# The gain and bias of a sine term as one ScalarE pass instead of parts of a VectorE and a GpSimd pass

### What is the reference?

```python
h = layernorm(x) * (1 + ca) + sa
x = x + ga * linear_attention(h)            # q, k, v, feature map elu + 1, output matrix
h = layernorm(x) * (1 + cb) + sb
hidden = h @ W1 + b1
imag = w_im * sin(theta + 0.1 * hidden)
act = relu(hidden + (cos(theta) * w_re + sin(theta) * w_im) * imag * 0.1)
x = x + gb * (act @ W2 + b2)
```

### What does the change do?

The sum of U and g times sine was one VectorE pass with a scale, and the bias b1 a GpSimd pass after it. Now ScalarE makes `g * sine + b1` in place, as one Identity pass with a scale and a bias right behind the sine, and VectorE adds U. The GpSimd pass is gone, and the relu waits for VectorE instead. `gcoef`, which only VectorE read, is now read by ScalarE, with a semaphore for it. Beside this, the blocks in the slots of ScalarE, VectorE, GpSimd and TensorE stand in another order, and some in a neighbouring slot.

```diff
             def sine(c, f):
                 act.wait_ge(fr_s, c + 1)
                 act.activation(wk[:, f % 4, :], wk[:, f % 4, :], ACT.Sin, scale=SIN_SCALE,
-                               bias=cst[:, c // FC // GPB, 2 * FC + f:2 * FC + f + 1]).then_inc(sn_s, 1)
+                               bias=cst[:, c // FC // GPB, 2 * FC + f:2 * FC + f + 1]).then_inc(sin_s, 1)
+                act.wait_ge(sin_s, c + 1)
+                if c == 0:
+                    act.wait_ge(gcoef_s, 1)
+                act.activation(wk[:, f % 4, :], wk[:, f % 4, :], ACT.Identity, scale=gcoef[:, f:f + 1],
+                               bias=cst[:, c // FC // GPB, FC + f:FC + f + 1]).then_inc(sn_s, 1)
 
             def act_high(c, f, few):
-                act.wait_ge(tb_s, c + 1)
+                act.wait_ge(t_s, c + 1)
...
             def add_sine(c, f):
                 dve.wait_ge(sn_s, c + 1)
-                dve.scalar_tensor_tensor(out=wk[:, f % 4, :], in0=wk[:, f % 4, :], scalar=gcoef[:, f:f + 1],
-                                         in1=U[f % 2][:, :], op0=ALU.mult, op1=ALU.add).then_inc(t_s, 1)
+                dve.tensor_tensor(wk[:, f % 4, :], U[f % 2][:, :], wk[:, f % 4, :], ALU.add).then_inc(t_s, 1)
...
-            def add_bias(c, f):
-                gp.wait_ge(t_s, c + 1)
-                gp.tensor_scalar(wk[:, f % 4, :], wk[:, f % 4, :], 1.0, cst[:, c // FC // GPB, FC + f:FC + f + 1],
-                                 ALU.mult, ALU.add).then_inc(tb_s, 1)
```

More of the change, by code:

```diff
@@ L203, in adaln_block @@
         tr_h, h2_hi_s, h2_lo_s = sem("tr_h"), sem("h2_hi_s"), sem("h2_lo_s")
-        f1_mm, y_s, fr_s, sn_s, t_s, tb_s, ahi_s, alo_s, f2_mm = (
-            sem(n) for n in ("f1_mm", "y_s", "fr_s", "sn_s", "t_s", "tb_s", "ahi_s", "alo_s", "f2_mm"))
-        z_s, y_out = sem("z_s"), sem("y_out")
+        f1_mm, y_s, fr_s, sin_s, sn_s, t_s, ahi_s, alo_s, f2_mm = (
+            sem(n) for n in ("f1_mm", "y_s", "fr_s", "sin_s", "sn_s", "t_s", "ahi_s", "alo_s", "f2_mm"))
+        gcoef_s, z_s, y_out = sem("gcoef_s"), sem("z_s"), sem("y_out")
         y0_mm, y_last = sem("y0_mm"), sem("y_last")
@@ L488, in window @@
                     c = C + f
-                    if f == 3 + late and do_b:
-                        rstd_b(J)
                     if f == 0 and do_a:
                         rstd_a(H)
[L493 to L506, removed]
                     if f == 5 and do_b and do_next(b, g):
                         q_times_ksum(J + 1, b + 1, g)
-                    if f == 6 and do_b and do_next(b, g):
-                        q_scale(J + 1, b + 1, g)
+                    if f == 4 and do_kv:
+                        feature_q(H - 1, b + LEAD - 1 if g == 0 else b + LEAD, 1 - g)
+                    if f == 0 and do_kv:
+                        feature_k(H - 1)
+                    if f == 1 + late and do_b:
+                        rstd_b(J)
+                    if f == 7 and do_b and do_next(b, g):
+                        q_scale(J + 1, b + 1, g)
+                    if f == 7 and not first:
+                        residual(G - 1, *((b, 0) if g else (b - 1, 1)))
+                    if f == 2 and do_b:
+                        post_add(J, bj, gj)
+                    if f == 2 and do_a:
+                        pre_add(H, b + LEAD, g)
             windows(window)
-            add_bias(GROUPS * FC - 1, FC - 1)
             gp.wait_ge(post_s, 2 * GROUPS)
@@ L683, in window @@
                     c = C + f
-                    if f == 1 and do_kv:
-                        exps(H - 1, 0)
                     if f == 6 and g == 0 and not is_last(b):
@@ L689, in window @@
                         negative_part(H - 1, 2)
[L690 to L693, removed]
                     turns(c, f)
@@ L696, in window @@
                         act_high(c - 2, (f - 2) % FC, first and f < 4)
-                    if f == 2 and g == 0 and not is_last(b):
+                    if f == 7 and do_a:
+                        negative_part(H, 0)
+                    if f == 0 and do_kv:
+                        negative_part(H - 1, 3)
+                    if f == 3 and g == 0 and not is_last(b):
                         copy_kx(b + 1)
-                    if f == 6 and do_a:
-                        negative_part(H, 0)
+                    if f == 3 and do_a:
+                        hT_high(H, 0, g)
+                    if f == 1 and do_kv:
+                        exps(H - 1, 0)
                     if f == 3 and do_a:
                         hT_high(H, 1, g)
+                    if f == 5 + late and do_b:
+                        h2_high(J, 1, 1 - g)
+                    if f == 1 and do_kv:
+                        exps(H - 1, 1)
                     if f == late and do_b:
                         copy_qT(J, 0)
+                    if f == 7 and do_a:
+                        negative_part(H, 1)
+                    if f == 5 and g == 0 and not is_last(b):
+                        scale_kx(b + 1)
+                    if f == late and do_b:
+                        copy_qT(J, 1)
                     if f == 4 + late and do_b:
                         h2_high(J, 0, 1 - g)
[L707 to L712, removed]
                     sine(c, f)
[L714 to L717, removed]
             windows(window)
@@ L769, in sine_factors @@
                 link(dve.tensor_tensor(th[:, 0, :], th[:, 10, :], th[:, 11, :], ALU.add))
-                link(dve.scalar_tensor_tensor(out=gcoef[:, :], in0=th[:, 0, :], scalar=0.1, in1=th[:, 2, :],
-                                              op0=ALU.mult, op1=ALU.mult))
+                dve.scalar_tensor_tensor(out=gcoef[:, :], in0=th[:, 0, :], scalar=0.1, in1=th[:, 2, :],
+                                         op0=ALU.mult, op1=ALU.mult).then_inc(gcoef_s, 1)
             def modulation(i, bank):
@@ L1052, in window @@
                     c = C + f
+                    if f == 5 + late and do_b:
+                        h2_low(J, 0, 1 - g)
+                    if f == 2 + late and do_b:
+                        stats_b(J, 0, bj, gj)
+                    if not (first and f == 0):
+                        add_sine(c - 1, (f - 1) % FC)
                     if f == 0 and do_kv:
                         add_qk_row(H - 1, 3, b + LEAD - 1 if g == 0 else b + LEAD)
-                    if f == 7 and g == 0 and not is_last(b):
-                        mask_kv(b + 1)
+                    fraction(c, f)
                     if f == 6 and do_a:
                         add_qk_row(H, 0, bh)
[L1059 to L1062, removed]
+                    if not (first and f < 2):
+                        act_low(c - 2, (f - 2) % FC)
+                    if f == 5 + late and do_b:
+                        h2_low(J, 1, 1 - g)
                     if f == 0 and do_a:
                         stats_a(H, bh, g)
-                    if f == 4 + late and do_b:
-                        apply_b(J, bj, gj)
+                    if f == 0 and g == 1 and not is_last(b):
+                        gate_m(b + 1)
+                    if f == 2 and not first:
+                        gate_out(G - 1, before[0])
+                    if f == 7 and do_a:
+                        add_qk_row(H, 2, bh)
+                    if f == 3 and do_a:
+                        hT_low(H, 0, g)
                     if f == 7 and do_b and do_next(b, g):
                         normaliser(J + 1)
[L1069 to L1081, removed]
                     if f == 0 and do_a:
@@ L1084, in window @@
                     if f == 1 + late and do_b:
-                        stats_b(J, 0, bj, gj)
+                        add_x(J, 0, bj, gj)
+                    if f == 3 and g == 0 and not is_last(b):
+                        ks_rows(b + 1)
+                    if f == 6 and g == 0 and not is_last(b):
+                        mask_kv(b + 1)
+                    if f == 3 + late and do_b:
+                        apply_b(J, bj, gj)
                     if f == 2 + late and do_b:
                         stats_b(J, 1, bj, gj)
-                    if f == 4 + late and do_b:
-                        h2_low(J, 0, 1 - g)
+                    if f == 3 and do_a:
+                        hT_low(H, 1, g)
+                    if f == 6 and do_a:
+                        add_qk_row(H, 1, bh)
                     if f == 1 + late and do_b:
                         add_x(J, 1, bj, gj)
[L1092 to L1097, removed]
             windows(window)
@@ L1419, in window @@
                     c = C + f
-                    if f == 3 and do_a:
-                        transpose_a(H)
                     ffn_up(c, G, g, f)
+                    if f == 3 and do_kv:
+                        sum_kv(H - 1, 1)
+                    if f == 7 and do_a:
+                        project(H, 1)
+                    if f == 6 and do_a:
+                        project(H, 0)
                     if f == 7 and do_a:
                         project(H, 2)
[L1425 to L1428, removed]
```

(16 more changed lines are left out.)

### Where does the old version spend its time?

One profiled execution on the slowest core, in us unless ns is written; L12 is line 12 of the kernel. 1 busy time (PEld: TensorE's weight loads), 2 busy tenths in 40 slices (PEclk: granted clock), 3 DMA queues, 4 the chain that ended last, 5 costly groups with the idle time before them and its releaser, 6 DMA issues.

```text
span 683.0 us, 11156 instructions
## 1 busy us (share of the span) xinstructions
PE 656.8 (96%) x3863; PEld 576.4 (84%) x3863; DVE 563.9 (83%) x1107; ACT 451.0 (66%) x748; POOL 443.0 (65%) x513
## 2 busy tenths in 40 slices
PE   7897889999999999999999999999999999899996
PEld 7585679888889898888888888888989889798985
DVE  5848668988888888898889888989789868788975
ACT  1476287867667686767758686667768585565663
POOL 2055875758668685768758685767758564856552
PEclk8899999999999999999999999999999999999999
DMA  6403010010100102010110102020000001000100
GB/s 218 173 1 138 17 70 1 16 55 1 65 36 18 55 1 100 17 55 1 40 63 15 55 1 101 15 56 2 20 21 16 31 1 40 6 35 0 39 32 31
DMA packets 12539, 28.33 MB, mean 41 GB/s; under 512 B 1258, under 2 KB 7476, under 8 KB 11588
## 3 DMA queue, kind: packets, MB, share of 16 engines
q1 hardware_dynamic: 12352, 27.59, 11.9%
q10 hardware_dynamic: 132, 0.05, 0.0%
HBM read 19.19 MB, written 8.44 MB: 40 GB/s over the span
## 4 chain that ended last, share of the span: by engine, by line
PE 82%; DVE 7%; POOL 4%; ACT 4%; issue 2%; DMA 1%; ACTq 0%; POOLq 0%; DVEq 0%
PE Y L1124 8%; PE Y L1125 8%; PE U L1124 8%; PE Y L1126 8%; PE U L1126 8%; PE U L1125 8%; PE Q L1242 7%; PE KV L1171 4%; PE V L1171 4%; PE Q L1124 4%; PE Q L1125 3%; PE Q L1126 3%; PE Q L1224 2%; PE Q L1254 2%; PE Q L1143 2%
## 5 line engine op out<-in xcount | busy, mean ns | idle before, releaser
L439 POOL TENSOR_SCALAR wk<-wk,cst 128x512 f32<-128x512 f32 x128 | 96.6, 755 | 97.7 <-DVE wk L955 97.7
L1124 PE MATMUL Y<-w_hi,a_hi 128*128 128x256 f32 x512 | 145.6, 284 | 2.6 <-DVE a_lo L961 2.0
L1125 PE MATMUL Y<-w_lo,a_hi 128*128 128x256 f32 x512 | 144.2, 282 | 0.0
L1126 PE MATMUL Y<-w_hi,a_lo 128*128 128x256 f32 x512 | 143.0, 279 | 0.0
L603 ACT ACTIVATE nt<-U,cst 128x512 int32<-128x512 f32 x128 | 87.6, 684 | 77.0 <-PE U L1126 76.7
L609 ACT ACTIVATE wk<-wk,cst 128x512 f32<-128x512 f32 x128 | 92.4, 722 | 38.3 <-DVE wk L948 38.1
L1124 PE MATMUL U<-h_hi,w_hi 128*128 128x512 f32 x256 | 109.2, 427 | 6.4 <-DVE wk L955 3.6
L961 DVE SCALAR_TENSOR_TENSOR a_lo<-wk,a_hi 128x512 fp32r<-128x512 f32 x128 | 112.2, 877 | 2.7 <-ACT a_hi L617 2.7
L948 DVE SCALAR_TENSOR_TENSOR wk<-U,nt 128x512 f32<-128x512 f32 x128 | 87.9, 686 | 29.5 <-ACT nt L603 29.3
L1124 PEld LDWEIGHTS Y<-w_hi,a_hi 128*128 128x128 f32 x512 | 96.2, 188 | 10.9 <-DVE a_lo L961 4.8
L955 DVE SCALAR_TENSOR_TENSOR wk<-wk,gcoef,U 128x512 f32<-128x512 f32 x128 | 93.2, 728 | 10.7 <-ACT wk L609 10.5
(11 more groups left out here) (173 smaller groups left out, 1424.9 us busy)
## 6 DMA issues: line engine op xcount, KB each, us to landing
out<-xr SPq DMA_DIRECT2D x15, 512.0 KB, 2.9
xr<-in_L_attn_x SPq DMA_DIRECT2D x7, 1024.0 KB, 4.8
xr<-in_L_ffn_W SPq DMA_DIRECT2D x2, 1024.0 KB, 6.6
qk_b<-full_rows SPq DMA_DIRECT2D x7, 256.0 KB, 4.3
xr<-in_L_attn_x SPq DMA_DIRECT2D x2, 512.0 KB, 6.2
q_ring<-in_L_wmod SPq DMA_DIRECT2D x1, 1024.0 KB, 9.3
ga_b<-full_rows SPq DMA_DIRECT2D x8, 128.0 KB, 3.0
go_b<-full_rows SPq DMA_DIRECT2D x8, 128.0 KB, 3.7
```

Source lines behind the costliest of these rows:

```text
L439: gp.tensor_scalar(wk[:, f % 4, :], wk[:, f % 4, :], 1.0, cst[:, c // FC // GPB, FC + f:FC + f + 1], ALU.mult, ALU.add).then_inc(tb_s, 1)
L1124: pe.matmul(out, a[0], b[0], start=first, stop=False)
L1125: pe.matmul(out, a[0], b[1], start=False, stop=False)
L1126: return pe.matmul(out, a[1], b[0], start=False, stop=last)
```

### How fast was the old version?

| | before |
|---|---|
| time, median of 3 runs | 688.0 us (685.17 to 690.53) |
| time of the profiled execution | 685.89 us |
| span of the profile | 683.0 us |
| PE (TensorE matmul) busy | 656.8 us, 96% |
| DVE (VectorE) busy | 563.9 us, 83% |
| ACT (ScalarE) busy | 451.0 us, 66% |
| POOL (GpSimd) busy | 443.0 us, 65% |
| chain that ended last | PE 82%, DVE 7%, POOL 4%, ACT 4% |
| granted TensorE clock, mean | 0.986 |

### What was expected?

The prediction took TensorE to bound the kernel where the change acts. It summed 0 in the middle and gains at the ends to about -2 us on 688, forecasting 686 us, with a range of 679 to 698.

### Faster or slower?

Run time went up by 0.94%.

With the change the kernel takes 692.75 us (median of 7 runs, 690.49 to 695.57), against 687.3 us before (7 runs, 685.16 to 690.53): a ratio of 1.0094, with a 95% interval of 1.0067 to 1.012. It became slower by about 6 us, where 2 us less had been forecast. The profiled execution took 692.75 us, its span is 691.0 us. (In the lists ahead of the prediction `project(1)` stands in slot 6; by the diff it moves to slot 7.)

What follows compares the result with a forecast made beforehand.

Steps and rivals of the forecast that it cites:

- None of this lies on the path there: the sum is 0.: Middle stretch, 305 to 380 us: TensorE is always busy, so changed work on ScalarE and GpSimd adds 0 us.
- 86%: ScalarE's predicted busy share between 305 and 380 us: 65 of 75 us, with some 16 new passes adding 11 us.
- Work taken off GpSimd as a gain or nothing: 128 bias passes of 755 ns leave GpSimd, 97 us; no cost in the middle, earlier feature_q at the ends.
- only reorders: TensorE's list: the change leaves its work as it is and moves only the order; no time was given for this.
- The gain at the ends: From 530 us on: perhaps 2 us off TensorE's holes through an earlier GpSimd chain, and 0.4 us in the last drain.
- The price of the pass: Each of 128 new ScalarE Identity passes priced like the Identity out of PSUM, 684 ns, about 88 us in all.
- The way to the other side: Twelve full windows: U bank free one pass later, exponential slots overfill ScalarE, 1 us stall each, 700 us; slower by over 1%: 0.30.

### Why was the prediction wrong, point by point?

The main cause: the new pass lengthens ScalarE's list, at places where other engines wait for what stands behind it. In the new order without the pass the kernel took 686.4 us, with the pass at its place but with nobody waiting for its output 691.26, and with the change as it is 692.75. So the pass costs 6.3 us, of which 4.9 come from its time on ScalarE alone. The rest, 1.5 us, would be the longer way of the data, but the intervals of the last two overlap, so that this share isn't settled.

- **"None of this lies on the path there: the sum is 0."** This step failed: the term is 6.3 us in all and not 0, and 1.4 of it fall in the ten windows of the middle. The reason given was that TensorE was busy for the whole of a middle stretch and that ScalarE would reach only 86% of it. The 86% came true (65.05 of 75 us), but a mean share doesn't price a pass in a list that is worked in order. With the new arithmetic alone, every block in its old place, ScalarE was still only 75% busy over the span, and the kernel took 735.03 us, 49 more: over 10 us of copies, exponentials, table loads, sines and passes in one piece held up the chain that ends in the transposes of the norm. With nobody waiting for the pass it was still 732.91 us.
- **Work taken off GpSimd as a gain or nothing.** The prediction saw the 97 us of bias passes only as relief. In the old order they had also held GpSimd's next blocks back from VectorE's norm. With them gone the norm's four passes took 4.1 us in every second window, beside GpSimd's sums and products, where they took 1.4 before, and TensorE waited 3.2 us for them. No run took the bias passes out alone, so their share of the 49 us is open. In the changed kernel, with its new order, this collision doesn't occur: the norm's passes take 409 ns each, against 416 before.
- **The order taken as "only reorders".** The prediction gave the moved blocks neither a price nor a worth. They are what keeps the new arithmetic from costing 49 us: with it, the old order took 735.03 us and the new one 692.75. Without the new pass the new order, GpSimd's relief included, is worth nothing (686.4 us): it lost 6.2 us in the first eleven windows and won 5.2 behind them.
- **The gain at the ends.** The prediction expected about 2 us there and gave the credit to GpSimd. TensorE's holes from 530 to 660 us did shrink, from 5.2 to 1.5 us, and the three windows from the twelfth to the fourteenth became 2.7 us shorter. Moving one block back, VectorE's normaliser ahead of the sum, lost 5.0 us in those windows and won 4.0 in the ten before them, 692.18 us in all: the gain there hangs on that block's new place. In the last drain no gain came: the forecast was 0.4 us, but the pass stands in a round of ScalarE and VectorE of 2.94 us for a chunk, longer than TensorE's 2.8, and the end became 0.8 us longer.
- **The price of the pass.** 684 ns were taken from an Identity with one operand from memory, reading PSUM; the pass, with two, reading SBUF, took 816. Over 128 passes that is 17 us more of ScalarE.
- **The way to the other side.** It was named as the bank of the first product (U) that comes free one pass later, with ScalarE overfilled in the slots with the exponentials, at 700 us. The overfilled slots are what the runs showed. The late bank is not: in the whole run after, TensorE's matmuls waited 1.0 us for it and its weight loads 2.3, and most of the loss stayed when the sum no longer waited for the pass.

### What carries over to other kernels?

An engine with idle time takes more work for nothing only if the work doesn't stand ahead of something that others wait for; look for the slots where its list is already full (here the exponentials with their two table loads), not at its mean share. A pass taken out of a list moves up what stands behind it, and that can come to run beside work of another engine that then takes longer. A change of arithmetic and a change of order made together have to be run apart and together: here the new arithmetic cost 49 us in the old order, and the new pass 6 in the new one; the old order without either pass is the run that is missing. A pass on the chain can be tested for occupancy by letting it work aside on a tile that nobody reads.

### What was not expected of the hardware?

A ScalarE pass with scale and bias from memory took 816 ns where the same tile took 620 ns with neither. VectorE's sum became 52 ns shorter (728 to 676) when it lost its scale. VectorE's norm pass took 404 ns with no product or sum of GpSimd beside it and 1058 ns with one all along, in one and the same run; that GpSimd is the cause was not tested by itself. In the profile a TensorE wait can hide in the busy time: between 155 and 525 us no wait of the matmuls for a_lo is listed in the changed kernel, only waits of the weight loads (4.4 us in 10), since the modelled end of the last matmul covers them; the distance between starts shows them (178.80 to 179.20 us at one of them, 0.40 us where 0.23 is usual).
